# Ten of sixteen attention tiles split instead of eight, their low parts on GpSimd, and weight chains with an operand in PSUM

## The diff under test

Quarters now have three and two split tiles in turn (WPPP, WWPP), ten of 16, and the ring has five places. All low parts of layer 1 are made by GpSimd, which gets an order of its own (POOL_ORDER). GpSimd weights, copies and splits the g rows of a quarter with one instruction each for the whole and for the split tiles, where there was one for each tile. The copy of x into x_stage moves from GpSimd to a DMA. In layer 1's weight chain the difference of maxima is folded into ScalarE's exponential, as its bias; the product with the row sums moves to GpSimd; and the last product is a tensor_scalar for each tile. In layer 0's chain the minimum and the factors lie in PSUM (pair[0]). The orders on the engines are new.

```diff
-WHOLE = (0, 1)
-SPLIT = (2, 3)
+KIND = ('WPPP', 'WWPP', 'WPPP', 'WWPP')
 HALVES = (slice(0, 2), slice(2, 4))
-NW, NS = len(WHOLE), len(SPLIT)
-HL_RING = 4
-PE_ORDER = ("SPSPPSSP", "PTSPSPPSS", "PSPSPSPS", "PGSPSSPSP")
-ACT_ORDER = ("H2 H3 E0 E1 H6 E2 E3".split(), "H3 T0 E0 E1 H6 E2 E3".split(), "H3 E0 E1 H6 E2 E3".split(),
-             "H3 E0 E1 D0 E2 E3 D1".split())
-DVE_ORDER = ("M0 L2 M1 L3 M2 M3".split(), "L2 T0 M0 L3 M1 A0 M2 M3".split(), "L2 M0 L3 M1 A1 M2 M3".split(),
-             "L2 G0 M0 L3 M1 D0 M2 A2 R0 M3 W0 D1 A3 R1 W1".split())
+HL_RING = 5
+FLAT = "".join(KIND)
+IS_SPLIT = [k != "W" for k in FLAT]
+N_SPLIT = sum(IS_SPLIT)
+N_WHOLE = NQ * NT - N_SPLIT
+N_BY = {k: FLAT.count(k) for k in "PD"}
...
+PE_ORDER = ('SSPSPSPP', 'TPSPSPSPS', 'PSSPPSSP', 'PGSSPSPSP')
+ACT_ORDER = ('H2 H3 H6 E0 E1 H7 E2 E3'.split(),
+             'H5 T0 H6 H7 E0 E1 E2 E3'.split(),
+             'E0 E1 H6 E2 E3'.split(),
+             'H3 E0 E1 D0 E2 E3 D1 H5'.split())
+DVE_ORDER = ('M0 M1 M2 M3'.split(),
+             'T0 A0 M0 M1 M2 M3'.split(),
+             'M0 M1 A1 M2 M3'.split(),
+             'G0 M0 M1 D0 A2 M2 M3 D1 R0 W0 R1 W1 A3'.split())
+POOL_ORDER = ('G0 L1 L2 L3'.split(),
+             'G0 L2 L3'.split(),
+             'L1 G0 L2 L3'.split(),
+             'G0 L2 L3 R0 T0 R1'.split())
...
-        hlh = [r[:, 2 * L + i * 2 * QW:2 * L + i * 2 * QW + QW] for i in range(HL_RING)]
-        hll = [r[:, 2 * L + i * 2 * QW + QW:2 * L + (i + 1) * 2 * QW] for i in range(HL_RING)]
+        spare = o + 2 * N
+        assert spare + max(0, 2 * HL_RING - 2 * NQ) * QW <= 4 * L + 2 * N + RING * 4 * N
+        homes = [2 * L + i * QW for i in range(2 * NQ)] + [spare + i * QW for i in range(2 * HL_RING - 2 * NQ)]
+        homes = [r[:, a:a + QW] for a in homes]
+        hlh, hll = [homes[2 * i] for i in range(HL_RING)], [homes[2 * i + 1] for i in range(HL_RING)]
...
-        nmin, zsum, zrec = st0[:, 8:12], st0[:, 12:16], st0[:, 48:52]
-        diff, efac = st0[:, 64:80], st0[:, 80:96]
+        zsum, zrec = st0[:, 12:16], st0[:, 48:52]
+        diff = st0[:, 64:80]
+        nmin, efac = pair[0][:, N:N + 4], pair[0][:, N + 16:N + 32]
...
+            def x_chunks(b):
+                sp.wait_ge(s_x1, b * NG + NG)
+                sp.dma_start(xs[:, :], xr[:, 0:N]).then_inc(s_xs, 16)
+                with sp.Fori(0, NG - 1) as g:
+                    sp.wait_ge(s_w1[1], Groups(sp, b, g, NG)(1, 1))
+                    sp.dma_start(xs[:, :], xr[:, bass.ds(g * N + N, N)]).then_inc(s_xs, 16)
...
                 def efac(h):
-                    act.wait_ge(s_df1[h], gi(1, 2))
-                    act.activation(efac1[:, :, HALVES[h]], diff1[:, :, HALVES[h]], ACT.Exp).then_inc(s_e1[h], 1)
+                    act.wait_ge(s_mn1[h], gi(1, 2))
+                    for t in range(HALVES[h].start, HALVES[h].stop):
+                        ins = act.activation(efac1[:, :, t], nm1[:, :, t], ACT.Exp, bias=nmin1[:, t:t + 1], scale=-1.0)
+                    ins.then_inc(s_e1[h], 1)
...
-                    dve.wait_ge(s_mn1[h], nxt(1, 1))
-                    dve.tensor_tensor(diff1[:, :, c], nmin1[:, c].unsqueeze(1).broadcast_to([P, NQ, 2]), nm1[:, :, c],
-                                      ALU.subtract).then_inc(s_df1[h], 1)
                 def row_sums(h):
                     c = HALVES[h]
-                    for t in range(c.start, c.stop):
-                        home = score_home(uses, b, (NQ - 1) * NT + t, first_run)
-                        dve.wait_ge(home.s_free, home.given_up)
-                    dve.wait_ge(s_e1[h], nxt(1, 1))
-                    dve.tensor_tensor(ez1[:, :, c], efac1[:, :, c], z1[:, :, c], ALU.mult).then_inc(s_ez1[h], 1)
                     dve.wait_ge(s_ez1[h], nxt(1, 1))
                     dve.tensor_reduce(zsum1[:, c], ez1[:, :, c].rearrange("p q t -> p t q"), AXX, ALU.add).then_inc(
                         s_zs1[h], 1)
@@ -1139,8 +1195,9 @@
                     dve.wait_ge(s_zs1[h], nxt(1, 1))
                     dve.reciprocal(zrec1[:, c], zsum1[:, c]).then_inc(s_zr1[h], 1)
                     dve.wait_ge(s_zr1[h], nxt(1, 1))
-                    dve.tensor_tensor(wgt1[:, :, c], efac1[:, :, c], zrec1[:, c].unsqueeze(1).broadcast_to([P, NQ, 2]),
-                                      ALU.mult).then_inc(s_w1[h], 1)
+                    for t in range(c.start, c.stop):
+                        ins = dve.tensor_scalar(wgt1[:, :, t], efac1[:, :, t], zrec1[:, t:t + 1], None, ALU.mult)
+                    ins.then_inc(s_w1[h], 1)
...
+                def g_whole(q):
+                    c = slice(0, FIRST_SPLIT[q])
+                    if q == 0:
+                        pool.wait_ge(s_w1[0], gi(1, 1))
+                    pool.tensor_tensor(gwh[q % 2][:, c, 0:CI], rows[:, c, :],
+                                       wgt1[:, q, c].unsqueeze(2).broadcast_to([P, c.stop, CI]),
+                                       ALU.mult).then_inc(s_gw, 1)
+                def g_split(q):
+                    c = slice(FIRST_SPLIT[q], NT)
+                    if q == 0:
+                        for half in range(2):
+                            pool.wait_ge(s_w1[half], gi(1, 1))
+                    hi_half, lo_half = ghl[q % 2][:, c, 0:CI], ghl[q % 2][:, c, CI:P]
+                    pool.wait_ge(s_g, gi(NQ, q))
+                    pool.tensor_tensor(part[:, 0:NT - c.start, :], rows[:, c, :],
+                                       wgt1[:, q, c].unsqueeze(2).broadcast_to([P, NT - c.start, CI]),
+                                       ALU.mult).then_inc(s_gt, 1)
+                    pool.wait_ge(s_gt, gi(NQ, q + 1))
+                    pool_copy(hi_half, part[:, 0:NT - c.start, :],
+                              zeros[:, 0:CI].unsqueeze(1).broadcast_to([P, NT - c.start, CI])).then_inc(s_gh, 1)
+                    pool.wait_ge(s_gh, gi(NQ, q + 1))
+                    pool.tensor_tensor(lo_half, part[:, 0:NT - c.start, :], hi_half.bitcast(F32), ALU.subtract).then_inc(s_g, 1)
+                def lo(n):
+                    q, t = n // NT, n % NT
+                    m = split_at(n)
+                    pool.wait_ge(s_hi1, gi(N_SPLIT, m + 1))
+                    pool.tensor_tensor(hll[m % HL_RING], f[:, q % NQ, t, :], hlh[m % HL_RING].bitcast(F32),
+                                       ALU.subtract).then_inc(s_lo1["P"], 1)
+                def row_products(h):
+                    c = HALVES[h]
+                    for t in range(c.start, c.stop):
+                        home = score_home(uses, b, (NQ - 1) * NT + t, first_run)
+                        pool.wait_ge(home.s_free, home.given_up)
+                    pool.wait_ge(s_e1[h], nxt(1, 1))
+                    pool.tensor_tensor(ez1[:, :, c], efac1[:, :, c], z1[:, :, c], ALU.mult).then_inc(s_ez1[h], 1)
+                def theta_copy():
+                    wait_given_up(pool, uses, use_1("theta", first_run))
+                    for t in range(NT):
+                        home = score_home(uses, b, (NQ - 1) * NT + t, first_run)
+                        pool.wait_ge(home.s_full, home.filled)
+                        pool_copy(th[:, t * P:(t + 1) * P], tn[:, t * P:(t + 1) * P].bitcast(F32),
+                                  zeros[:, 0:P]).then_inc(s_th, 1)
                 for q in range(NQ):
-                    if has_pv:
-                        pool.wait_ge(s_acc[q % 2], gi(2, CREDIT + q // 2))
-                        for t in range(NT):
-                            if q == 0 and t in (HALVES[0].start, HALVES[1].start):
-                                pool.wait_ge(s_w1[t // HALVES[1].start], gi(1, 1))
-                            g_rows, weight = rows[:, t, :], wgt1[:, q, t:t + 1].broadcast_to([P, CI])
-                            if t in WHOLE:
-                                pool.tensor_tensor(gwh[q % 2][:, WHOLE.index(t), 0:CI], g_rows, weight,
-                                                   ALU.mult).then_inc(s_gw, 1)
-                                continue
-                            i = SPLIT.index(t)
-                            m = q * NS + i
-                            hi_half, both = ghl[q % 2][:, i, 0:CI], part[:, i, :]
-                            pool.tensor_tensor(both, g_rows, weight, ALU.mult).then_inc(s_gt, 1)
-                            pool.wait_ge(s_gt, gi(NQ * NS, m + 1))
-                            pool_copy(hi_half, both, zeros[:, 0:CI]).then_inc(s_gh, 1)
-                            pool.wait_ge(s_gh, gi(NQ * NS, m + 1))
-                            pool.tensor_tensor(ghl[q % 2][:, i, CI:P], both, hi_half.bitcast(F32),
-                                               ALU.subtract).then_inc(s_g, 1)
-                        pool.wait_ge(s_g, gi(NQ * NS, q * NS + NS))
-                    if has_scores and q == 1:
-                        if has_pv:
-                            wait_given_up(pool, uses, use_1("g", False) - PER_G1)
-                        else:
-                            pool.wait_ge(s_x1, b * NG + NG)
```

(103 more changed lines are left out.)

26 lines of the change are left out of this document (11 added, 15 removed).

## What the kernel has to compute

```
# layer 0
xn = group_norm(x)                      # 32 groups
q, k, v = wq xn + bq, wk xn + bk, wv xn + bv
x = x + wo (softmax(q^T k / sqrt(128), over m) applied to v) + bo
# layer 1, CI = 64
theta, phi, g = theta_w x + theta_b, phi_w x + phi_b, g_w x + g_b
attention = softmax(theta^T phi, over j)       # 4096 x 4096
out[c, j] = sum over i of g[c, i] * attention[i, j]
x = x + W_w out + W_b
```

## The kernel as it stood

| What | Value |
|---|---|
| time, median of 3 runs | 3285.32 us (3282.41 to 3293.66) |
| profiled execution, its own time | 3290.6 us |
| its span | 3288.9 us |
| busy over the span | PE 2965.5 us (90%), DVE 2729.7 (83%), ACT 2149.0 (65%), POOL 1933.5 (59%) |
| busy in the 160 us from 560 to 720 us, inside layer 1 of the first image | PE 152.41, DVE 141.13, ACT 106.89, POOL 55.21 us |
| granted TensorE clock in that stretch | 1.00 |
| POOL busy in tenths, first ten of 40 slices | 1788884334 |

### Profiler output for the unedited kernel

One profiled execution on the slowest core, in us unless ns is written; L12 is line 12 of the kernel. 1 busy time (PEld: TensorE's weight loads), 2 busy tenths in 40 slices (PEclk: granted clock), 3 DMA queues, 4 the chain that ended last, 5 costly groups with the idle time before them and its releaser, 6 DMA issues.

```text
span 3288.9 us, 41509 instructions
## 1 busy us (share of the span) xinstructions
PE 2965.5 (90%) x11280; PEld 2049.7 (62%) x11280; DVE 2729.7 (83%) x2975; ACT 2149.0 (65%) x3209; POOL 1933.5 (59%) x1845
## 2 busy tenths in 40 slices
PE   5999988999799998999979999899997999989998
PEld 3777765555567766555556777555555777756654
DVE  6888868888788886888868888688887888868888
ACT  3677766666367776666547777666655677766664
POOL 1788884334278888333427888733333888873333
PEclk9999999999999999999999999999999999999999
DMA  3667750000367774000047777400004677730001
GB/s 99 158 160 165 166 128 0 0 0 23 106 155 168 163 167 114 1 0 0 32 110 161 165 164 162 103 1 0 0 35 127 160 165 161 165 83 0 0 0 51
DMA packets 303542, 297.33 MB, mean 90 GB/s; under 512 B 35554, under 2 KB 298338, under 8 KB 302946
## 3 DMA queue, kind: packets, MB, share of 16 engines
q1 hardware_dynamic: 302208, 296.10, 37.9%
q10 hardware_dynamic: 1250, 0.23, 0.0%
HBM read 19.37 MB, written 8.39 MB: 8 GB/s over the span
## 4 chain that ended last, share of the span: by engine, by line
PE 35%; DVE 21%; issue 20%; POOL 12%; SPq 5%; ACT 4%; DMA 1%; DVEq 0%; ACTq 0%; POOLq 0%
POOL operands_r L1311 9%; PE bank_pair L653 8%; PE score_slot L507 8%; PE score_slot L593 7%; DVE st L993 6%; SPq L461 5%; DVE st L1030 3%; PE bank_pair L663 3%; DVE work L987 3%; DVE operands_r L1097 3%; PE bank_pair L535 2%; PE bank_pair L537 2%; PE bank_pair L536 2%; DVE acc L1090 2%; ACT work L776 2%
## 5 line engine op out<-in xcount | busy, mean ns | idle before, releaser
L507 PE MATMUL score_slot<-operands_r 128*128 128x512 f32 x3072 | 796.9, 400 | 75.7 <-ACT work L765 62.8
L776 ACT ACTIVATE work<-score_slot,st 128x1024 f32<-128x1024 f32 x488 | 544.8, 1116 | 414.5 <-DVE st L993 407.1
L1311 POOL TENSOR_TENSOR operands_r<-acc,operands_r 128x1024 fp32r<-128x1024 f32 x256 | 608.0, 2392 | 285.3 <-ACT operands_r L788 283.8
L1030 DVE TENSOR_REDUCE st<-score_slot 128x1 f32<-128x1024 f32 x496 | 594.8, 1210 | 192.1 <-PE score_slot L507 188.7
L507 PEld LDWEIGHTS score_slot<-operands_r 128*128 128x128 f32 x3072 | 569.8, 190 | 248.8 <-ACT work L765 95.1
L765 ACT ACTIVATE work<-score_slot,st 128x1024 f32<-128x1024 f32 x512 | 568.0, 1110 | 178.8 <-DVE st L1030 164.0
L993 DVE TENSOR_REDUCE st<-score_slot 128x1 f32<-128x1024 f32 x488 | 595.4, 1221 | 85.7 <-PE score_slot L593 73.9
L593 PE MATMUL score_slot<-operands_r 128*128 128x512 f32 x1952 | 619.2, 439 | 45.7 <-ACT work L776 35.9
L1311 POOL TENSOR_TENSOR operands_r<-work,operands_r 128x1024 fp32r<-128x1024 f32 x256 | 609.5, 2397 | 73.6 <-ACT operands_r L788 73.3
L987 DVE STREAM_TRANSPOSE work<-work 128x1024 f32<-128x1024 f32 x512 | 620.0, 1228 | 20.8 <-ACT work L765 11.4
L653 PE MATMUL bank_pair<-work,g_whole 128*128 128x512 f32 x1024 | 481.8, 595 | 34.3 <-POOL g_whole L1363 34.3
(11 more groups left out here) (151 smaller groups left out, 3151.7 us busy)
## 6 DMA issues: line engine op xcount, KB each, us to landing
acc<-work SPq DMA_DIRECT2D x1024, 128.0 KB, 2.3
work<-work SPq DMA_DIRECT2D x1024, 128.0 KB, 2.3
work<-in_x SPq DMA_DIRECT2D x20, 512.0 KB, 5.8
x_residual<-in_x SPq DMA_DIRECT2D x4, 2048.0 KB, 7.8
out<-x_residual SPq DMA_DIRECT2D x16, 512.0 KB, 2.7
wk_sb<-wk_t ACTq DMA_DIRECT2D x1, 64.0 KB
setup_only<-wo_t ACTq DMA_DIRECT2D x1, 64.0 KB
setup_only<-wq_t SPq DMA_DIRECT2D x1, 64.0 KB
```

Source lines behind the costliest of these rows:

```text
L507: ins = mm(s[:, c * N:(c + 1) * N], a[:, t * P:(t + 1) * P], kk[:, q * QW + c * N:q * QW + (c + 1) * N], start=first, stop=last)
L776: act.activation(f[:, q, t, :], home.bank[:, :], ACT.Exp, bias=nm1[:, q, t:t + 1], accum_out=z1[:, q, t:t + 1]).then_inc(home.s_free, 1)
L1030: dve.tensor_reduce(dst, slot[u % 2][:, :], AXX, ALU.max, negate=True).then_inc(s_max, 1)
L1311: pool.tensor_tensor(in_blocks(ptl[i]), swapped_pair(n), in_blocks(pth[i].bitcast(F32)), ALU.subtract).then_inc(s_lod, 1)
```

## Measured

Change in run time: +0.3%.

The kernel after takes 3297.6 us (median of 8 runs, 3289.88 to 3303.84) against 3287.4 us for the kernel before (8 runs, 3281.08 to 3293.66): a ratio of 1.003, with a 95% interval of 1.0016 to 1.0044. It is slower by 0.3%, where 3238 us were forecast.

What follows compares the result with a forecast made beforehand. The prediction took TensorE to set the pace in layer 1, with GpSimd's round right beside it. It summed 3285 - 40 (layer 1) - 7 (layer 0) = 3238 us, range 3200 to 3275.

Steps and rivals of the forecast that it cites:

- 40 us for layer 1: Layer 1: the gain counted from two more split tiles an iteration, 35 to 45 us, not all 51.
- 7 us for layer 0: Layer 0: the gain counted from faster VectorE products in the softmax weight chain, 5 to 10 us over 32 groups.
- TensorE sets the pace of layer 1: Layer 1: TensorE, busy 152.4 of 160 us, sets the pace, so 51 us taken off it count nearly in full.
- GpSimd's danger: Layer 1: GpSimd's load of about 35 us plus 4 us waits makes 39 to 40 us, beside TensorE's 39.5.
- 32 equal iterations make up layer 1: Layer 1: two more tiles split in each of 32 iterations, 64 x 0.8 = 51 us off TensorE.
- layer 0's chain of softmax weights: Layer 0: 16-column products fall from 0.91 to near 0.2 us, 2.5 us of VectorE a group; 5 to 10 us gained.
- The strongest counter-case: Layer 1: GpSimd becomes the bottleneck, waits add 1.5 us an iteration, 48 us, to 3333; slower by over 0.3%: chance 0.10.

## Review

### Why the prediction was wrong

The forecast was 3285 less 40 us for layer 1 less 7 us for layer 0. In the traces layer 0 gained 32 us, and layer 1, with its last passes and the passage from layer 0, lost 46.

**The main cause.** The change consists of two nearly independent parts of opposite sign. Layer 0's weight chain with one operand in PSUM, put alone into the kernel before, made it 36 us faster (3289.7 to 3254.0 us). Everything else cost about 46 us, so that the whole is 10 us slower (3287.4 to 3297.6). What cost it is the time of the low parts on GpSimd, 2.38 us each, where VectorE had taken 1.3: with the same subtraction done on half the columns, and nothing else altered, the kernel took 3239.7 us, 58 us less than after. Halving ScalarE's copies in place of it gave 3.5 us, which is within the spread of the runs. That 3239.7 lies beside the forecast of 3238 is luck. The halved subtraction takes 1.29 us, as VectorE's did, so the price of moving the subtraction to a slower engine is as good as gone from that kernel. Even so 36 of its 48 us are layer 0's, and against the kernel with that repair alone (3254.0) the rearrangement gains 14 us, not 40.

**That TensorE sets the pace of layer 1, so that work taken off it counts nearly in full, and VectorE does not: this step failed, already for the kernel before.** In the chain that ended last before, an iteration of 41.6 us had 21.4 us on TensorE and 12.9 us on VectorE, 3.3 of these its low parts. A piece of it (start us, us, what):

```profile
643.32 1.34 DVE operands_r L1097
644.65 1.14 DVE st L993
645.79 1.14 DVE operands_r L1097
646.93 0.19 ACT work L776
...
647.16 1.19 PE score_slot L593 x4
```

Two low parts and a maximum on VectorE stand there ahead of an exponential and the next scores. In the chain of the kernel after, TensorE stands alone for 28.9 us; then come 13.2 us in which the last maximum, exponential, weights and g rows, and three low parts in a row (7.04 us on GpSimd), set the time. TensorE's busy share of 95% before said nothing of this. With eight tiles split and the low parts on GpSimd the iteration took 43.3 us, with ten 42.2. So of the 1.6 us that two more split tiles take off TensorE, 1.1 were there, beside orders that were laid out for ten.

**That GpSimd's danger can be priced by its load: this step failed too, and cost the most.** The load was forecast well: 2.40 us a subtraction (measured 2.377) and about 35 us an iteration (125.5 us busy in 160, 33 us an iteration of 42.2). With 4 us of waits it came to 39 to 40 us, and was set against TensorE's 39.5 us: that comparison was the mistake. GpSimd was idle for 9 us an iteration, in the second half, and still held up the first, since the low parts come in bursts behind the g rows, and exponentials and second products wait for each. The low parts were part of the chain on VectorE, at 1.3 us each; on an engine that takes 1.8 times as long they grew to 7.04 us in one piece. The Trainium skill, in "GPSIMD Engine Reference", section "3.1 Elementwise — side-by-side cycle accounting", has a two-input addition with N = 2048 in fp32 at 1.96 times VectorE's time on GpSimd. The subtraction on 1,024 columns here took 2.377 against 1.298 us, 1.8 times, which is near it.

**That 32 equal iterations make up layer 1: the last pass was left out.** At the end of an image the second products of the last group run with no scores between them. There is nothing to hide ten subtractions behind. That stage, with the start of the next image, went from 481.5 to 500.8 us over four images, nearly as much as all the iterations lost, and back to 472.7 in the traced execution with the low parts halved and to 478.8 in that with eight of them. The waits of the kernel after in that stage (778 to 860 us; total us, times, longest) name it, L1443 being the low parts:

```profile
DVE acc L1154 <- PE bank_pair L725: 16.9, 4, 10.2
...
PEld bank_pair L725 <- POOL operands_r L1443: 9.0, 5, 3.6
PE bank_pair L725 <- POOL operands_r L1443: 6.1, 5, 2.8
```

**That layer 0's chain of softmax weights would give 5 to 10 us: the mechanism right, the size wrong, 36 us where 7 were counted.** The products on 16 columns did fall to 0.17 us as forecast, about 2.6 us of VectorE a group, 82 us over 32 groups. I took little of this to be on the path. 36 us came of it, 1.1 us a group. The chain that ended last before had VectorE at 21% of the span, a figure that I had not weighed.

**The strongest counter-case** was named rightly, GpSimd with waits in the weight chain, at 32 times 1.5 us, 3333 us in all. Measured over the 28 intervals from one iteration to the next, seven an image, it was 0.7 us (20.5 / 28), the last passes added as much again, and layer 0 hid most of both: hence 3298 us.

**The clock.** TensorE's granted clock fell to the lower level, 1.2 GHz, for 147 us against 58 us. One low stretch, of 3.4 us, began at 729.2 us, where TensorE had stood idle for 1.96 us up to 728.57 us, behind ScalarE's copies and an exponential; an idle time of the same length that ended at 686.42 us was followed by none. The two low stretches between 560 and 740 us fell into iterations of 42.8 and 42.7 us, and each next iteration took 41.6, so that the mean stayed 42.2. The clock isn't the cause of the loss: with ScalarE's copies halved the clock stayed at the full level in nearly all iterations and they took 42.15 us all the same, as in the mean of the kernel after. It does cost time once GpSimd no longer sets the stretch between two iterations: with the low parts halved, the seven of 24 iterations with a low stretch took 1.6 us more each (42.1 against 40.5).

**What stays open.** With low parts halved an iteration still takes 40.5 us at full clock where 41.6 less 1.6, that is 40.0, were to be had; halving the copies too gave 40.4. With eight tiles split as before, but the low parts on GpSimd and the new orders, an iteration took 43.3 us against 41.6. Its chain holds no low part, which points to the orders, but no run separated the two. The best orders for ten tiles were not sought.

### What to carry to other kernels

Before a busy share names the engine that sets the pace, read the chain that ended last over one iteration: here TensorE was 95% busy and had half of the chain. Before work moves to a slower engine whose load "fits", follow one item through the chain: if another engine waits for it, its duration counts, not the engine's share. Look at passes without overlap (first, last) by themselves, since they pay the full price. And when a change bundles a small independent repair with a large rearrangement, time the repair alone: here three changed lines were worth 36 us, and the rearrangement ate them.

### What the runs showed of the hardware

A VectorE product on 16 columns with both inputs in SBUF took 0.907 us in the mean while GpSimd ran its subtractions, and 0.168 us with one input in PSUM. One by one, such a product that began 0.54 us behind a GpSimd subtraction took 1.87 us and ended 0.03 us behind it; two that began with GpSimd idle took 0.18 and 0.17 us. A 1,024-column subtraction on VectorE with both inputs in SBUF took 1.23 us beside no GpSimd instruction and 1.298 us in the mean beside a lightly loaded GpSimd. Beside a loaded one the mean was 1.736 us, and three of 13 took 3.12 to 3.14 us.

The Trainium skill, in "SBUF — State Buffer", section "Who interferes with whom", says that a VectorE instruction with two SBUF inputs contends with a GpSimd instruction that reads SBUF, and calls the ports that the two share an exclusive lock. The traces agree, and show the second to start waiting for the first to end: the 3.12 us subtraction began 0.34 us behind a GpSimd one of 2.39 us and ended 1.07 us behind it, a little less than the 1.23 us that it takes alone.

GpSimd's subtraction took 1.286 us for 512 columns and 2.377 us for 1,024; a straight line through the two leaves a fixed part of 0.2 us, an estimate.
